# Attention over a graph with a row maximum found ahead: the first maximum block of a step moves between the score tiles of another

## The chip, the core and the metric

One core of a Trainium2 chip runs the whole program. The metric is the device time of one execution in microseconds; the time before is 2500.82, the median of three runs (2500.12 to 2504.42). In the names below PE is TensorE, DVE is VectorE, ACT is ScalarE, POOL is GpSimd and SP is SyncE, which only issues DMAs.

## What is computed

One layer of a graph network, 3327 nodes with 256 features: attention masked by the adjacency matrix, then a mixture of experts. The change touches the attention, which is this part of the reference:

```
adj = maximum(adjacency_matrix, eye(n))
keys, queries, values = (einsum('nj,hjk->hnk', node_matrix, W) for W in (Wks, Wqs, Wvs))    # 8 heads of 64
atts = einsum('hqk,hmk->hqm', queries, keys) / key_dim ** 0.5
atts = atts - 1e+16 * (1.0 - adj)[None, :, :]
atts = softmax(atts, axis=-1)
return einsum('hqm,hmk,hko->qo', atts, values, Wo)
x = x + gnn(layernorm(x)),   then   x = x + mixture_of_experts(layernorm(x))
```

## The kernel before

The program has three stages: `project` (queries, keys and values), `attend` and `mix` (the output projection and the experts). Nodes are padded to 26 tiles of 128, and 13 chunks of 256 queries.

`attend` does 13 chunks x 8 heads = 104 steps. A step computes one head's attention for one chunk. The scores stand with the keys on the partitions: 26 score tiles of 128 keys x 256 queries, each made of three matmuls into one piece of PSUM (L712 the product in fp16, L713 the low halves and the negated row maximum, L714 the mask). They are worked in eight parts (`GROUPS`, 4, 3, 3, 3, 3, 3, 3 and 4 tiles) with two score buffers. For each part ACT computes the exponential twice, as f32 (L641) and as fp16 (L643), DVE (POOL for part 3) subtracts the two for the low half (L555, L508), and PE weighs the values with both halves (L728 and L730, four matmuls a tile).

The row maximum has to be known before a step's first score. So it is found ahead, over two steps, in 14 maximum blocks of up to 512 keys, seven for each of the chunk's two query tiles: PE computes a block of plain scores into a ring of two PSUM halves (L691), DVE adds the mask and reduces (L542: the reduction, and a short read of its result that gives the ring half back). `WITH_GROUP` says which part of which step carries which block. After block 13 DVE takes the maximum (L547, L549), PE turns it into a row (`row_turn`, L699, into the same ring), ACT copies the row into the operand of L713 (`row_copy`, L633), and the ring is free for the blocks of the step after.

All orders are written out by hand, one program for each engine; each engine runs its own in order, and semaphores tie them. Those that matter here:

- A score part waits for ACT to be done with the part before the last (`probs_done`, L706); the first part of a step also for the row copy (`row_done`, L708) and for two loads.
- A low half (L554) waits for ACT's second exponential of its part. Weighing (L722) waits for the low half.
- Maximum blocks 0 and 1 wait for the two copies of the row turn (L688), since these read the ring; block b from 2 on waits for DVE to be done with block b - 2 (L690). Block 0 waits for its step's queries too in every other step (L771).

In part 6 (`g == 6`) of step s, PE runs the row turn of step s + 1, the four score tiles of part 7, block 0 of step s + 2, and the weighing of part 5. In part 7 it runs blocks 1 and 2, the four score tiles of part 0 of step s + 1, and the weighing of part 6. ACT makes the row copy ahead of the exponentials of part 6, DVE reduces block 0 ahead of the low half of part 6. In the rows below a step is told by the time of its row copy.

Of the kernel before, what the change touches and what calls it, by code (L numbers as in the profile page):

```python
# [365 lines left out]
def attend(nc, adj, adj_t, eye, q_dram, K, K2, V, spare, att_dram):  # L366


    with ExitStack() as ctx:
# [47 lines left out]
        def over_pairs(eng, pair_of_steps):  # L417

            def chunk(c, parity, last):
                with eng.Fori(0, PAIRS - 1) as pair:
                    pair_of_steps(c * H + pair * 2, c, pair, parity, parity, last)
                pair_of_steps(c * H + 2 * (PAIRS - 1), c, PAIRS - 1, parity, None if last else 1 - parity, last)

            with eng.Fori(0, CHUNKS // 2) as two:
                chunk(two * 2, 0, False)
                chunk(two * 2 + 1, 1, False)
            chunk(CHUNKS - 1, 0, True)  # L430

        def wait_low_half(eng, s, g):

            groups, done = (POOL_GROUPS, pool_lo_done) if g in POOL_GROUPS else (DVE_GROUPS, lo_done)
            eng.wait_ge(done, s * len(groups) + groups.index(g) + 3)
# [245 lines left out]
        @block.tensor  # L681
        def _(pe):
            def max_block(n, h, parity, b):

                tile, kb = divmod(b, MAXBLOCKS)
                cols = min(MAXCOLS, N - kb * MAXCOLS)
                if b < 2:
                    pe.wait_ge(row_done, n * 2 + b + 1)  # L688
                else:
                    pe.wait_ge(ring_free, n * 2 * MAXBLOCKS + b - 1)  # L690
                pe.matmul(ring[:, b % 2, 0:cols], Q[:, parity, h, tile * P:(tile + 1) * P],  # L691
                          K[:, h, kb * MAXCOLS:kb * MAXCOLS + cols], start=True, stop=True).then_inc(ring_full, 1)

            def row_turn(n):

                pe.wait_ge(neg_done, n + 1)
                for tile in range(2):
                    pe.wait_ge(ring_free, (n + 1) * 2 * MAXBLOCKS + tile - 1)
                    pe.matmul(ring[:, tile, 0:P], neg[:, tile, :], ident[:, :],  # L699
                              start=True, stop=True).then_inc(ring_full, 1)  # L700

            def score(s, u, h, parity, g, i):

                n, t = s * NG + g, FIRST[g] + i
                if i == 0:
                    pe.wait_ge(probs_done, n + 1)  # L706
                if i == 0 and g == 0:
                    pe.wait_ge(row_done, s * 2 + 4)  # L708
                    pe.wait_ge(q2_in[u], 8 * (s - u) + 16)
                    pe.wait_ge(k2_in[u], 8 * (s - u) + 16)  # L710
                o = scores[:, g % 2, i * C:(i + 1) * C]
                pe.matmul(o, K[:, h, t * P:(t + 1) * P], Q[:, parity, h, :], start=True, stop=False)  # L712
                pe.matmul(o, K2[:, u, t * P:(t + 1) * P], Q2[:, u, :], start=False, stop=False)  # L713
                last = pe.matmul(o, identb[:, :], masks[parity][:, 1, t * C:(t + 1) * C], start=False, stop=True)  # L714
                if i == GROUPS[g] - 1:
                    last.then_inc(scores_done, 1)

            def weigh(s, u, h, g, i):

                n, t = s * NG + g, FIRST[g] + i  # L720
                if i == 0:
                    wait_low_half(pe, s, g)  # L722
                if i == 0 and g == 0:
                    pe.wait_ge(out_copied, s + 1)
                for tile in range(2):
                    at = slice(i * C + tile * P, i * C + (tile + 1) * P)

                    pe.matmul(outp[:, u, tile, 0:VW], prob_hl[:, g % 2, HI, at], V[:, t, h, :],  # L728
                              start=(t == 0 and tile == 0), stop=False, skip_group_check=True)
                    last = pe.matmul(outp[:, u, tile, 0:DK + 1], prob_hl[:, g % 2, LO, at], V[:, t, h, 0:DK + 1],  # L730
                                     start=False, stop=(t == TILES - 1), skip_group_check=True)
                if i == GROUPS[g] - 1:
                    last.then_inc(used, 1)

            pe.sem_inc(scores_done, 1)
            pe.sem_inc(used, 2)
            pe.wait_ge(const_a, 1)
            pe.wait_ge(q_in, 32)

            for b in range(2 * MAXBLOCKS):  # L740
                max_block(0, 0, 0, b)
            row_turn(0)
            for g in (6, 7, 8):
                for b in WITH_GROUP[g][1]:
                    max_block(1, 1, 0, b)
                for i in range(GROUPS[g - 7]) if g > 6 else ():
                    score(0, 0, 0, 0, g - 7, i)

            def pair_of_steps(step, c, pair, parity, nxt, last):
                def the_step(ahead):  # L750

                    if ahead < 2:
                        return step + ahead, ahead, pair * 2 + ahead, parity
                    if nxt is None:
                        return None
                    return step + ahead, ahead % 2, (ahead - 2 if nxt != parity else pair * 2 + ahead), nxt

                for u in range(2):
                    s, _, h, _ = the_step(u)

                    for g in range(1, NG + 1):
                        ahead, blocks = WITH_GROUP.get(g, (0, ()))
                        other = the_step(u + ahead)
                        if g == 6 and the_step(u + 1):
                            row_turn(s + 1)

                        def max_blocks():
                            for b in blocks if other else ():
                                if b == 0 and ahead + u == 2:
                                    beyond = nxt != parity  # L770
                                    pe.wait_ge(q_in, 32 * (PAIRS * (c + 1) + 1) if beyond else 32 * (PAIRS * c + pair + 2))  # L771
                                max_block(other[0], other[2], other[3], b)

                        if g != 6:
                            max_blocks()
                        scored = the_step(u + (g + 1) // NG)
                        for i in range(GROUPS[(g + 1) % NG]) if scored else ():
                            score(scored[0], scored[1], scored[2], scored[3], (g + 1) % NG, i)
                        if g == 6:
                            max_blocks()  # L780
                        for i in range(GROUPS[g - 1]):
                            weigh(s, u, h, g - 1, i)

            pe.wait_ge(piece_done, 2 * H)
            over_pairs(pe, pair_of_steps)


# [698 lines left out]
```

## Time and profile before

| | |
|---|---|
| median of three runs | 2500.82 us (2500.12 to 2504.42) |
| profiled execution, its span | 2497.34 us, 2495.3 us |
| PE, PE weight loads, DVE, ACT, POOL busy | 2162.6, 1750.0, 1983.7, 1775.2, 510.8 us |
| score matmuls, three lines | 2704 each, 0.27 us as recorded |
| maximum blocks on PE (L691), their reductions on DVE (L542) | 1456 each |
| low halves on DVE (L555) | 728 |

The busy time of PE is an upper figure: records of matmuls that follow each other overlap, so how long one holds the engine is read from the distance of two starts. A group of the profile gathers all instructions of a line; the order within a step is in the timeline.

### The profile page before, as it was taken

The page shows a single profiled execution, that of the slowest core. Times are in us where ns is not written, and L with a number is a line of the kernel's source. Part 1 is how long each engine was busy: PE and PEld are TensorE (multiplying, and loading weights), DVE is VectorE, ACT ScalarE, POOL GpSimd, SP SyncE. Part 2 cuts the span into 40 slices and gives each one's busy share as a digit, 9 for nine tenths or more (in the row PEclk, how much of TensorE's full clock was granted, in tenths as well). Part 3 has the DMA queues.
Part 4 walks back from the last instruction along what each step waited for, and adds up shares of the span by engine and source line. Part 5 has one row for each costly group of instructions (what it writes and reads, how often), then busy time and mean ns, then how long its engine had stood idle before and what let it go on. Part 6 is the DMA issues. An engine that isn't in the chain of part 4 may idle for free. (4 is left out here: it accounts for less than half of the span.)

```text
span 2495.3 us, 76967 instructions
## 1 busy us (share of the span) xinstructions
PE 2162.6 (87%) x23837; PEld 1750.0 (70%) x23838; DVE 1983.7 (79%) x4548; ACT 1775.2 (71%) x2572; POOL 510.8 (20%) x510
## 2 busy tenths in 40 slices
PE   4959999999999999999999999999999976526993
PEld 2627777777777777777777777777777754415883
DVE  4638998899898898889998999888988957673445
ACT  2448888788887888888887888888888763312541
POOL 2001111111111111111111111111111118404772
PEclk9979999999999999999999999999999988757997
DMA  5762223222322232223332333223222125414666
GB/s 143 172 185 69 85 74 90 79 82 74 94 77 76 82 93 78 75 82 91 80 86 72 82 89 86 73 76 93 81 76 65 34 87 198 129 42 85 149 148 211
DMA packets 190039, 239.88 MB, mean 96 GB/s; under 512 B 78752, under 2 KB 146080, under 8 KB 189600
## 3 DMA queue, kind: packets, MB, share of 16 engines
q1 hardware_dynamic: 177488, 207.87, 31.2%
q0 software_dynamic: 8832, 26.22, 3.4%
q10 hardware_dynamic: 3536, 3.41, 0.4%
q8 instruction: 107, 1.75, 0.3%
q14 instruction: 76, 0.62, 0.1%
HBM read 141.09 MB, written 29.49 MB: 68 GB/s over the span
## 5 line engine op out<-in xcount | busy, mean ns | idle before, releaser
L641 ACT ACTIVATE prob<-scores 128x768 f32<-128x768 f32 (+1 forms) x832 | 725.6, 872 | 162.3 <-PE scores L714 140.1
L555 DVE TENSOR_TENSOR prob_hl<-prob,prob_hl 128x768 f16<-128x768 f32 (+1 forms) x728 | 750.7, 1031 | 9.3 <-ACT prob_hl L643 9.2
L712 PE MATMUL scores<-Q,K 128*128 (+1 forms) x2704 | 741.5, 274 | 14.0 <-issue 3.1
L713 PE MATMUL scores<-Q,K 128*128 128x256 f16 x2704 | 739.9, 274 | 0.0
L643 ACT ACTIVATE prob_hl<-scores 128x768 f16<-128x768 f32 (+1 forms) x832 | 727.5, 874 | 1.7 <-PE outp L730 1.7
L542 DVE CUSTOM_DVE_ANT_0 ring<-ring,mask 128x512 f32<-128x512 f32 (+1 forms) x784 | 498.6, 671 | 134.4 <-PE ring L691 125.9
L728 PE MATMUL outp<-V,prob_hl 128*128 (+1 forms) x5408 | 587.7, 222 | 2.5 <-DVE prob_hl L555 2.1
L691 PE MATMUL ring<-K,Q 128*128 (+2 forms) x1456 | 492.2, 372 | 92.5 <-DVE blockmax L542 45.8
L730 PE MATMUL outp<-V,prob_hl 128*128 (+1 forms) x5408 | 565.8, 194 | 0.0
L728 PEld LDWEIGHTS outp<-V,prob_hl 128*128 128x128 f16 x5408 | 493.6, 98 | 14.2 <-DVE prob_hl L555 3.0
L730 PEld LDWEIGHTS outp<-V,prob_hl 128*128 128x128 f16 x5408 | 484.6, 99 | 20.4
L542 DVE CUSTOM_DVE_ANT_0 ring<-ring,spare 128x512 f32<-128x512 f32 (+1 forms) x672 | 427.2, 671 | 74.5 <-PE ring L691 66.8
L714 PE MATMUL scores<-mask,identb 128*128 128x256 bf16 x1456 | 399.7, 274 | 0.0
L712 PEld LDWEIGHTS scores<-Q,K 128*128 (+1 forms) x2704 | 264.3, 98 | 119.3 <-issue 52.1
L714 PE MATMUL scores<-spare,identb 128*128 128x256 bf16 x1248 | 340.2, 273 | 0.0
L713 PEld LDWEIGHTS scores<-Q,K 128*128 128x128 f16 x2704 | 265.8, 98 | 42.9 <-issue 1.4
L519 POOL TENSOR_TENSOR out_sb<-out_sb 128x128 f32<-128x128 f32 x104 | 62.1, 597 | 1116.3 <-ACT out_sb L648 1116.3
L691 PEld LDWEIGHTS ring<-K,Q 128*128 (+1 forms) x1456 | 131.5, 97 | 217.7 <-issue 114.5
L508 POOL TENSOR_TENSOR prob_hl<-prob,prob_hl 128x768 f16<-128x768 f32 x104 | 171.2, 1646 | 486.4 <-ACT prob_hl L643 486.4
L542 DVE DVE_READ_ACCUMULATOR2_ANT blockmax<- 128x1 f32 x1456 | 204.7, 141 | 0.0
L714 PEld LDWEIGHTS scores<-mask,identb 128*128 128x128 bf16 x1456 | 143.4, 98 | 17.7
L714 PEld LDWEIGHTS scores<-spare,identb 128*128 128x128 bf16 x1248 | 122.1, 98 | 14.2
(181 smaller groups left out, 1954.3 us busy)
## 6 DMA issues: line engine op xcount, KB each, us to landing
K<-K SPq DMA_DIRECT2D x104, 416.0 KB, 3.9
stage<-in_adj SPq DMA_DIRECT2D x97, 416.0 KB, 3.3
stage<-in_adj_t SPq DMA_DIRECT2D x97, 416.0 KB, 4.1
stage<-in_we POOLq DMA_DIRECT2D x16, 512.0 KB, 5.1
q_dram<-qk SPq DMA_DIRECT2D x52, 128.0 KB, 2.4
K<-qk SPq DMA_DIRECT2D x52, 128.0 KB, 2.4
Q<-q_dram SPq DMA_DIRECT2D x104, 64.0 KB, 3.3
att_dram<-att SPq DMA_DIRECT2D x52, 128.0 KB, 2.2
```

Of the source, the lines that this page charges most:

```text
L508: g.tensor_tensor(prob_hl[:, i, LO, 0:cols], prob[:, i, 0:cols], prob_hl[:, i, HI, 0:cols], ALU.subtract).then_inc(pool_lo_done, 1)
L519: g.tensor_tensor(o[:, :, 0:DK], o[:, :, 0:DK], o[:, :, DK + 1:VW], ALU.add).then_inc(att_sum, 1)
L542: v.tensor_tensor_reduce(r, r, masks[parity][:, 0, bass.ds(tile * N + kb * MAXCOLS, cols)], 1.0, -3e38, ALU.add, ALU.max, blockmax[:, tile ...
L555: v.tensor_tensor(prob_hl[:, g % 2, LO, 0:cols], prob[:, g % 2, 0:cols], prob_hl[:, g % 2, HI, 0:cols], ALU.subtract).then_inc(lo_done, 1)
L641: a.activation(prob[:, g % 2, 0:cols], scores[:, g % 2, 0:cols], ACT.Exp)
L643: a.activation(prob_hl[:, g % 2, HI, 0:cols], scores[:, g % 2, 0:cols], ACT.Exp).then_inc(probs_done, 1)
L691: pe.matmul(ring[:, b % 2, 0:cols], Q[:, parity, h, tile * P:(tile + 1) * P], K[:, h, kb * MAXCOLS:kb * MAXCOLS + cols], start=True, stop= ...
L712: pe.matmul(o, K[:, h, t * P:(t + 1) * P], Q[:, parity, h, :], start=True, stop=False)
L713: pe.matmul(o, K2[:, u, t * P:(t + 1) * P], Q2[:, u, :], start=False, stop=False)
L714: last = pe.matmul(o, identb[:, :], masks[parity][:, 1, t * C:(t + 1) * C], start=False, stop=True)
L728: pe.matmul(outp[:, u, tile, 0:VW], prob_hl[:, g % 2, HI, at], V[:, t, h, :], start=(t == 0 and tile == 0), stop=False, skip_group_check=True)
L730: last = pe.matmul(outp[:, u, tile, 0:DK + 1], prob_hl[:, g % 2, LO, at], V[:, t, h, 0:DK + 1], start=False, stop=(t == TILES - 1), skip_g ...
```

## The change

In part 6 the call that issues the maximum block stands inside the loop over the score tiles, behind the second of the four, where it stood behind the loop. Nothing else is different.

```diff
                         for i in range(GROUPS[(g + 1) % NG]) if scored else ():
                             score(scored[0], scored[1], scored[2], scored[3], (g + 1) % NG, i)
-                        if g == 6:
-                            max_blocks()
+                            if g == 6 and i == 1:
+                                max_blocks()
                         for i in range(GROUPS[g - 1]):
                             weigh(s, u, h, g - 1, i)
```

The order of PE's instructions shows it. In the first step of a pair (here with the second mask buffer, `spare`), the third and fourth score tile of part 7 and block 0 stood like this; ISA and REGISTER_ALU are the sequencer's own work, waits among it, ahead of the matmul of the same line:

```order
L712 ISA
L712 MATMUL scores<-Q,K 128x256
L713 MATMUL scores<-Q,K 128x256
L714 MATMUL scores<-spare,identb 128x256
L712 ISA
L712 MATMUL scores<-Q,K 128x256
L713 MATMUL scores<-Q,K 128x256
L714 MATMUL scores<-spare,identb 128x256
L771 ISA
L688 REGISTER_ALU
L691 ISA x2
L691 MATMUL ring<-K,Q 128x512
```

The same place on PE now:

```order
L771 ISA
L688 REGISTER_ALU
L691 ISA x2
L691 MATMUL ring<-K,Q 128x512
L712 ISA
L712 MATMUL scores<-Q,K 128x256
L713 MATMUL scores<-Q,K 128x256
L714 MATMUL scores<-spare,identb 128x256
L712 ISA
L712 MATMUL scores<-Q,K 128x256
L713 MATMUL scores<-Q,K 128x256
L714 MATMUL scores<-spare,identb 128x256
```

The block's matmul, its register work and both its waits (L771, L688) went ahead of six score matmuls. In the second step of a pair the block comes without L771; the piece of PE's difference where it goes in, between the second and the third tile:

```order
 L713 MATMUL scores<-Q,K 128x256
 L714 MATMUL scores<-mask,identb 128x256
+L688 REGISTER_ALU
+L691 ISA
+L691 REGISTER_ALU
+L691 MATMUL ring<-K,Q 128x512
 L712 REGISTER_ALU
 L712 MATMUL scores<-Q,K 128x256
```

The same four rows are gone behind the fourth tile. DVE, ACT, POOL and SP have the same rows in the same order as before.

## Rows read from the trace of the kernel before

**Rows 1.** The page's 40 slices: PE's busy tenths, its granted clock

```profile
PE   4959999999999999999999999999999976526993
...
PEclk9979999999999999999999999999999988757997
```

**Rows 2.** By stage: us; busy (x count) of PE, PEld, DVE, ACT, POOL; PEclk, DMA

```profile
800.00:1200.00 400.00, 383.12 (x4471) 310.89 (x4469) 358.84 (x870) 339.97 (x475) 60.81 (x69) 1.00 0.30 82
```

**Rows 3.** Waits over the attention steps: who for whom, us, times, longest

```profile
DVE ring L542 <- PE ring L691: 175.9, 172, 3.3
ACT prob L641 <- PE scores L714: 139.6, 226, 3.4
...
PEld ring L691 <- DVE blockmax L542: 82.6, 218, 1.3
```

**Rows 4.** Timeline of DVE in one step: start, length, engine, line, [idle before]

```profile
1004.73 0.96 DVE L555 TENSOR_TENSOR prob_hl<-prob,prob_hl 128x768 f16<-128x768 f32 x1
1007.04 0.70 DVE L542 CUSTOM_DVE_ANT_0 ring<-ring,spare 128x512 f32<-128x512 f32 x1 [1.35 <-PE ring L691]
...
1007.66 0.95 DVE L555 TENSOR_TENSOR prob_hl<-prob,prob_hl 128x768 f16<-128x768 f32 x1
```

**Rows 5.** Timeline of PE, same step: row turn, score tiles, blocks 0 to 2

```profile
1005.05 0.28 PE L699 MATMUL ring<-ident,neg 128*128 128x128 f16 x2
...
1005.86 0.27 PE L712 MATMUL scores<-Q,K 128*128 x1
...
1006.41 0.27 PE L714 MATMUL scores<-spare,identb 128*128 128x256 bf16 x1
1006.52 0.38 PE L691 MATMUL ring<-K,Q 128*128 x1
1006.73 0.22 PE L728 MATMUL outp<-V,prob_hl 128*128 x1
...
1007.26 0.38 PE L691 MATMUL ring<-K,Q 128*128 x1
1007.94 0.39 PE L691 MATMUL ring<-K,Q 128*128 x1 [0.30 <-DVE blockmax L542]
1008.45 0.28 PE L712 MATMUL scores<-Q,K 128*128 x1
...
1009.66 0.27 PE L714 MATMUL scores<-spare,identb 128*128 128x256 bf16 x1
```

**Rows 6.** Timeline of ACT, same step: row copy, parts 6 and 7, next step

```profile
1005.31 0.44 ACT L633 ACTIVATE Q<-ring 64x128 f16<-64x128 f32 x2 [0.62 <-PE ring L699]
...
1006.48 0.81 ACT L643 ACTIVATE prob_hl<-scores 128x768 f16<-128x768 f32 x1
1007.17 1.03 ACT L641 ACTIVATE prob<-scores 128x1024 f32<-128x1024 f32 x1
...
1010.05 1.02 ACT L641 ACTIVATE prob<-scores 128x1024 f32<-128x1024 f32 x1 [0.93 <-PE scores L714]
```

**Rows 7.** Timeline of ACT and DVE later in that step: part 2

```profile
1015.95 0.82 ACT L643 ACTIVATE prob_hl<-scores 128x768 f16<-128x768 f32 x1
...
1016.66 0.14 DVE L542 DVE_READ_ACCUMULATOR2_ANT blockmax<- 128x1 f32 x1
1016.80 0.96 DVE L555 TENSOR_TENSOR prob_hl<-prob,prob_hl 128x768 f16<-128x768 f32 x1
```

**Rows 8.** Timelines of ACT and DVE, two other steps: row copy, low half, next copy

```profile
1022.96 0.44 ACT L633 ACTIVATE Q<-ring 64x128 f16<-64x128 f32 x2 [0.83 <-PE ring L699]
...
1025.27 0.95 DVE L555 TENSOR_TENSOR prob_hl<-prob,prob_hl 128x768 f16<-128x768 f32 x1
...
1079.86 0.44 ACT L633 ACTIVATE Q<-ring 64x128 f16<-64x128 f32 x2 [0.62 <-PE ring L699]
...
1082.54 0.95 DVE L555 TENSOR_TENSOR prob_hl<-prob,prob_hl 128x768 f16<-128x768 f32 x1
...
1097.96 0.44 ACT L633 ACTIVATE Q<-ring 64x128 f16<-64x128 f32 x2 [0.60 <-PE ring L699]
```

## The prediction, made before the run

> **What bounds the kernel now.** I went from the coarse views to the fine ones. The utilisation slices come first: the attention stage fills the middle of the span with PE at 9 and PEclk at 9 in nearly every slice [rows 1]. The table by stage says what a 9 is there: in 400 us PE is busy 383.1, DVE 358.8, ACT 340.0, at a granted clock of 1.00, the 2.4 GHz level [rows 2]. No engine is full: three engines at 96, 90 and 85% that hand work to each other in a ring. Then the price is not in the busy times but in the waits, so the list of waits is next [rows 3]: over the 104 attention steps DVE waits 175.9 us for ring blocks from PE, ACT 139.6 us for scores, and PE's weight loads for ring blocks 82.6 us for DVE. PE and DVE each wait for the other, which means a round trip between them.
>
> The timeline of one step shows the trip [rows 4 to 6]. I name the events by the step's sixth and seventh part:
> - PE turns the row maximum at 1005.05; ACT starts the row copy at 1005.31, two copies together 0.44 us long.
> - PE runs the four score tiles, twelve matmuls of 0.11, from about 1005.2 (the seventh at 1005.86); the last starts at 1006.41. Then comes maximum block 0 at 1006.52, and the weighing matmuls from 1006.73.
> - DVE starts its low half of part 5 at 1004.73 and is done by 1005.69. It stands still for 1.35 us until block 0's reduction starts at 1007.04, which is 0.52 after PE's block. It ends at 1007.66, and the low half of part 6 follows at once.
> - PE issues block 1 at 1007.26. Block 2 needs the ring half that DVE gives back with block 0's result, and starts only at 1007.94, 0.68 after block 1; the first score tile of the next step follows 0.51 later, at 1008.45.
> - ACT runs out of work and waits 0.93 us for these scores, to 1010.05.
>
> So one late matmul, block 0, is waited for by DVE directly, by PE through block 2 and by ACT through the scores behind that. Does the step's length hang on it? The trace holds a trial of its own [rows 4, 6, 8]: in the step that starts at 1079.86 DVE's low half of part 6 starts 2.68 after the row copy, in the one at 1005.31 it is 2.35. The first lasts 18.10 us to the next row copy, the second 17.65. DVE 0.33 late, the step 0.45 longer: the delay passes on in full. Both steps are the first of their pair, so their code is alike.
>
> **What the change moves.** No instruction is added or taken away. One matmul of 128x512, with its load of weights, its register work and its two waits (on Q's load and on the row copy) moves ahead of two score tiles on PE. The order of DVE, ACT, POOL and SP is the same, and no DMA is passed. It happens in 102 steps: the last two have no next step but one.
>
> *Block 0 and its reduction.* Six matmuls stand behind it now that stood ahead: 1005.86 to 1006.52 is 0.66 [rows 5]. Block 0 goes out near 1005.86, provided that its wait is met: the first of the two row copies ends at half of 0.44, near 1005.53 [rows 6], 0.33 ahead. DVE's reduction starts at 1006.38 instead of 1007.04; it was idle there, so nothing is pushed aside. It ends at 1007.00.
>
> *DVE's next instruction finds a new wait.* The low half of part 6 needs ACT's second exponential of that part, which ends at 1006.48 + 0.81 = 1007.29 [rows 6], and that hangs on the row copy, not on block 0. How fast DVE answers ACT is to be read later in the step: ACT ends at 1015.95 + 0.82 = 1016.77, DVE starts at 1016.80, 0.03 later [rows 7]. So the low half can start at 1007.32, not before; it started at 1007.66. Of 0.66 gained by block 0, 0.34 is left here and the other 0.32 becomes a wait for ACT.
>
> That gap differs by step. ACT's end lies 1.98 after the row copy in every step. The step at 1022.96: 1025.27 - 1024.94 - 0.03 = 0.30. The step at 1079.86: 1082.54 - 1081.84 - 0.03 = 0.67 [rows 8]. The same subtraction in each of the 102 steps gives 0.29 to 0.31 in 32 of them, 0.31 to 0.45 in 64 and 0.66 to 0.74 in six; together 38.2 us, 0.37 a step. That is DVE's share.
>
> *PE's block 2 and the next step's scores.* The ring half is free at about 1007.14 in place of 1007.80 (the reduction's end and a read of 0.14 as in [rows 7]). PE is then busy with weighing until block 1 at 1007.26, which does not move, since the matmuls ahead of it are the same ones. Block 2 follows at one block's length, 0.21 (1006.52 to 1006.73 [rows 5]): 1007.47, not 1007.94. Its followers wait one after another, also for part 6 on ACT (1007.29), and the first score then comes near 1007.9, against 1008.45: 0.47 to 0.54 earlier. ACT, which idles 0.93 there, takes all of it.
>
> *The two tiles that are pushed back.* The last score tile of part 7 ends one block later, 0.21. The scores are seen by ACT 0.39 after their last matmul starts (1009.66 to 1010.05 [rows 5, 6]), so 1006.41 + 0.21 + 0.39 = 1007.01. ACT is at work until 1007.17. The cover is 0.37 before and 0.16 after; if it were gone, ACT would begin part 7 late, but the low half of part 7 has 0.3 to spare and ACT 0.93. Cost nothing.
>
> *The rest of the step.* DVE has 0.34 less to go, ACT and PE some 0.5. Where DVE runs without a gap from part 6 to the row maximum, the step gets 0.3 shorter. Where DVE waits for ACT on the way, as for the low half at 1016.80 (free at 1016.66, 0.14 idle [rows 7]), DVE catches up by that, since ACT comes 0.5 earlier. Followed through the step at 1005.31, with the same durations, the next row turn comes 0.47 earlier; through the step at 1022.96, 0.29.
>
> **Bounds and sum.** From below: the poorest step's gain everywhere, 102 x 0.29 = 30 us. From above: the whole move of the scores everywhere, 102 x 0.54 = 55 us. Between them I take DVE's 38.2 and a tenth of it for the steps in which it catches up: 42 us, nearer to DVE's figure because DVE is the one that runs without a gap. The profiled execution took 2497.34 us, 2.04 around its span: 2455.3 after. It stands 3.5 us under the median of the runs, 2500.82; measured like the median, 2459. A change of 0.2%, 5 us, is what a measurement of this kernel can tell from none.
>
> **The rivals.**
> *No change.* The wait moves to ACT's exponential in full and the round trip is bound elsewhere, by PE: at 383.1 of 400 us busy it has little room. For it: PE's share. Against it: a matmul's records overlap (0.27 long, 0.11 apart [rows 5]), so 383.1 is not 96% of the array's time, and the late step of the trace would then have been caught up. Time 2501; 0.07.
>
> *Half of it.* Register work for block 0 in the middle of the tiles opens gaps of 0.1 to 0.2 in the stream of matmuls, or the seventh part's scores reach ACT late. At 0.15 a step, 15 us back: 2474; 0.09.
>
> *Slower: PE stands at block 0's wait.* PE takes its matmuls in program order. In the middle of the tiles the block has 0.66 less of work ahead of it; if the row copy is seen later than 1005.86, two score tiles and twelve weighing matmuls stand behind the wait too, where before only the weighing did. Up to 0.66 of such a wait block 0 would still come no later than today, and the scores would be paid with it; beyond that all is loss. If the wait hung on a release 0.9 late, 0.24 x 102 = 25 us: 2525. Against it: the copies follow the row turn by 0.26 in this step and take 0.44 in all, and the wait needs the first alone [rows 5, 6]; 0.33 to spare. 0.04.
> The Trainium skill, "TensorE: Matmul & The Clock Gate", Part 2, states the rule that speaks against the change: the queue pulls weight loads ahead, but matmuls themselves stay in program order. By that rule an early wait costs all that is queued behind it; by the rows it is met before PE gets there, so the rule and the forecast differ only if the row copy is late.
>
> **How the numbers follow.** The forecast has 0.80, with its own range of 2446 (55 us) to 2471 (30 us) on the median's footing; half of it 0.09, no change 0.07, slower 0.04. The range reaches over the half case to 2480. Faster by over 0.2%: the forecast, and nearly all of the half case, 0.88; same 0.07; slower 0.05.
>
> **What would show it.** Right: in DVE's waits the 1.35 before block 0 falls to about 0.7 and a new wait of about 0.3 for ACT stands before the low half of part 6; PE's block 2 follows block 1 at 0.21; ACT's 0.93 before the next step's scores falls to about 0.4; most row copies stand 16.9 to 17.4 apart. Wrong: score tiles three and four do not follow block 0 at 0.21; ACT waits for scores before part 7; steps as long as now with DVE's gap merely moved to a later place; or a granted clock under 1.00 in the attention stage.

## The result: 2438.84 us, and the profile after

| | before | after |
|---|---|---|
| median (runs) | 2500.47 us (2496.85 to 2504.42, 4) | 2438.84 us (2437.75 to 2445.3, 4) |
| profiled execution, span | 2497.34, 2495.3 us | 2437.75, 2435.5 us |

The ratio is 0.9759, 95% interval 0.9736 to 0.9781: 61.6 us less, where 42 had been forecast and 55 was the most that I allowed.

The head of the page and its slices, of the kernel after:

```profile
span 2435.5 us, 76967 instructions
...
PE 2147.7 (88%) x23837; PEld 1745.8 (72%) x23838; DVE 1982.6 (81%) x4548; ACT 1775.9 (73%) x2572; POOL 536.2 (22%) x510
...
PE   3959999999999999999999999999999956517993
...
PEclk9979999999999999999999999999999978658997
```

Against [rows 1] the picture is the same with a little less air in it; PE's clock is as it was. The stage table of after, columns as in [rows 2]:

```profile
800.00:1200.00 400.00, 392.05 (x4605) 320.13 (x4601) 369.46 (x898) 350.50 (x490) 67.44 (x70) 1.00 0.31 84
```

In equal 400 us PE is now busy 392.1 against 383.1, DVE 369.5 against 358.8, ACT 350.5 against 340.0. All three got denser together: the same work in less time. Where the time came from, the list of waits over the attention steps shows:

```profile
DVE ring L542 <- PE ring L691: 111.0, 208, 3.2
...
ACT prob L641 <- PE scores L714: 75.9, 214, 2.8
PEld ring L691 <- DVE blockmax L542: 70.2, 221, 1.3
...
DVE prob_hl L555 <- ACT prob_hl L643: 8.1, 43, 0.2
```

DVE's wait for ring blocks fell from 175.9 to 111.0 us, ACT's for scores from 139.6 to 75.9, against [rows 3]. The wait of DVE for ACT is new, and small.

The timeline of the same step of the program as in [rows 4 to 6], now with its row copy at 977.64. PE first, from the row turn to the next step's first score:

```profile
977.38 0.28 PE L699 MATMUL ring<-ident,neg 128*128 128x128 f16 x2
...
978.14 0.27 PE L714 MATMUL scores<-spare,identb 128*128 128x256 bf16 x1
978.25 0.38 PE L691 MATMUL ring<-K,Q 128*128 x1
978.46 0.27 PE L712 MATMUL scores<-Q,K 128*128 x1
...
979.01 0.27 PE L714 MATMUL scores<-spare,identb 128*128 128x256 bf16 x1
...
979.65 0.59 PE L691 MATMUL ring<-K,Q 128*128 x2
980.18 0.28 PE L712 MATMUL scores<-Q,K 128*128 x1
```

Block 0 stands between the tiles, 0.11 after the second and 0.21 ahead of the third; the register work left no gap. Blocks 1 and 2 (the row of two) follow each other at 0.21, and the first score is 0.32 behind block 2 (0.35 in the medians of the table below), where 0.51 lay before [rows 5]. DVE and ACT in the same step:

```profile
978.77 0.70 DVE L542 CUSTOM_DVE_ANT_0 ring<-ring,spare 128x512 f32<-128x512 f32 x1 [0.70 <-PE ring L691]
979.39 0.14 DVE L542 DVE_READ_ACCUMULATOR2_ANT blockmax<- 128x1 f32 x1
979.65 0.96 DVE L555 TENSOR_TENSOR prob_hl<-prob,prob_hl 128x768 f16<-128x768 f32 x1
```

```profile
977.64 0.44 ACT L633 ACTIVATE Q<-ring 64x128 f16<-64x128 f32 x2 [0.62 <-PE ring L699]
...
978.81 0.81 ACT L643 ACTIVATE prob_hl<-scores 128x768 f16<-128x768 f32 x1
979.50 1.03 ACT L641 ACTIVATE prob<-scores 128x1024 f32<-128x1024 f32 x1
...
981.78 1.02 ACT L641 ACTIVATE prob<-scores 128x1024 f32<-128x1024 f32 x1 [0.33 <-PE scores L714]
...
994.70 0.44 ACT L633 ACTIVATE Q<-ring 64x128 f16<-64x128 f32 x2 [0.83 <-PE ring L699]
...
1012.18 0.44 ACT L633 ACTIVATE Q<-ring 64x128 f16<-64x128 f32 x2 [0.84 <-PE ring L699]
```

DVE's gap ahead of block 0 is 0.70 (1.35 in [rows 4]); the low half of part 6 starts at 979.65, 0.03 after ACT's end at 978.81 + 0.81 = 979.62, as foretold, and only 0.12 after the read of block 0's result. ACT waits 0.33 for the next scores in place of 0.93, and the next row copy comes after 17.06 us; 17.65 before [rows 6, 8].

To see what the whole gain hangs on, I measured every step from one row turn to the next and sorted them: 77 ordinary steps, 19 at a chunk's turn (the last two of a chunk; DVE mends the next mask's diagonal there, and the expectations call them steps with a mend), and five at the turn of the outer loop, which last 20 to 23 us. Medians, in us after the row turn:

| | ordinary, before | after | chunk's turn, before | after |
|---|---|---|---|---|
| block 0's reduction starts (DVE) | 2.04 | 1.40 | 1.96 | 1.30 |
| low half of part 6 starts (DVE) | 2.66 | 2.26 | 2.57 | 2.27 |
| block 2 (PE) | 2.94 | 2.48 | 2.77 | 2.38 |
| next step's first score (PE) | 3.45 | 2.83 | 3.15 | 2.60 |
| length of the step, mean | 17.54 | 16.95 | 17.57 | 17.24 |

An ordinary step got 0.60 shorter, as much as its first score moved (0.62), and half as much again as the low half of part 6 (0.40). A step at a chunk's turn got 0.33 shorter, about as much as the low half moved (0.30), with the scores 0.55 earlier. The sum: 77 x 0.597 = 46.0 us, 19 x 0.326 = 6.2 us, the five turns 112.3 to 105.2 = 7.1 us, about 1 us in the first step and the last, which stand in neither class; 60.3 us from the first row turn to the last. The turns are told of at the end: those 7 us can't be put down to the change.

A single step at a chunk's turn stands in the rows of ACT above: 994.70 to 1012.18 is 17.48 us, and 17.78 before.

### The profile page after: what moved, and what is told of

It is laid out like the page before. It is cut to its first block and busy times, and to the rows that moved or that the text cites. A ratio compares the mean times of both kernels' runs of the same rounds, so it can differ in the third digit from the quotient of the medians.

```text
span 2435.5 us, 76967 instructions
## 1 busy us (share of the span) xinstructions
PE 2147.7 (88%) x23837; PEld 1745.8 (72%) x23838; DVE 1982.6 (81%) x4548; ACT 1775.9 (73%) x2572; POOL 536.2 (22%) x510
## 5 line engine op out<-in xcount | busy, mean ns | idle before, releaser
L691 PE MATMUL ring<-K,Q 128*128 (+2 forms) x1456 | 478.1, 370 | 57.5 <-ACTq L658 24.8
L519 POOL TENSOR_TENSOR out_sb<-out_sb 128x128 f32<-128x128 f32 x104 | 86.2, 829 | 1059.1 <-ACT out_sb L648 1059.1
```

The costliest lines, as they stand in the source:

```text
L519: g.tensor_tensor(o[:, :, 0:DK], o[:, :, 0:DK], o[:, :, DK + 1:VW], ALU.add).then_inc(att_sum, 1)
```

## The experiments

Two theories, from the table. **A, the score chain:** in ordinary steps the length follows the next step's first score, by way of ACT's exponentials and the low halves that wait for them; the low half of part 6 sets it only at a chunk's turn. **B, the DVE chain,** on which my sum had rested: the length follows the low half of part 6 throughout, and what is over comes from elsewhere. Ten kernels; each ratio is against runs of the kernel before in the same session. "Ordinary" and "chunk's turn" are the classes of the table.

**1. Block 0 one tile later.** It moves block 0 and the scores and leaves the low half nearly where it is.

```diff
-                            if g == 6 and i == 1:
+                            if g == 6 and i == 2:
```

> The changed kernel, with block 0 behind the third score tile in place of the second. Theory A (the step's length follows the next step's first score, which follows block 0 through the ring half and block 2; DVE's low half of part 6 sets it only in the 18 or so steps in which DVE also mends the mask): block 0's reduction comes 0.33 later than in the changed kernel, about 1.46 after the row copy, the first score 0.33 later, about 2.87, and some 78 steps are 0.33 longer: 2465 us, 26 of the 61 us lost. Theory B (the length follows DVE's low half of part 6, which waits for ACT): that low half starts at 2.07 in place of 2.01, so 0.06 in 102 steps, 6 us: 2445 us.

Measured: 2464.87 us, ratio 0.9865 (0.9849 to 0.9882). Low half of part 6 at 2.34 (0.08 later than in the changed kernel), first score at 3.14 (0.31 later), ordinary steps 17.22, 0.27 longer. At a chunk's turn, where the low half stays at 2.27, the first score comes 0.23 later and the step stays at 17.26. As A has it in both classes, and against B: for 0.08 of the low half the ordinary step would not pay 0.27.

**2. Block 0 ahead of all four tiles.**

```diff
-                        if g != 6:
-                            max_blocks()
+                        max_blocks()
...
-                            if g == 6 and i == 1:
-                                max_blocks()
```

> Block 0 ahead of all four score tiles of part 7, right behind the row turn, so that PE has to stand at its wait for the row copy. It tests the rival in which an early wait costs all that is queued behind it. Theory A: PE stands from about 0.1 before the row copy's start to 0.45 after it, the tiles, the weighing, blocks 1 and 2 and the next step's scores all come about 0.5 later than in the changed kernel, the first score at 3.05, which is near the kernel before (3.14): 2480 us, nearly back. Theory B: the low half of part 6 still starts at 2.01, only the low half of part 7 comes 0.1 late: 2450 us. The rival in its strong form, in which such a wait costs more than the move gives: over 2500 us.

Measured: 2481.09 us, 0.9931 (0.9914 to 0.9947). PE stands until block 0 leaves at 0.80 after the row turn; the tiles start at 1.03 in place of 0.19, the first score at 3.30. The low half starts at 2.26, exactly as in the changed kernel, and yet 42 of the 61 us are gone. This is the price of the slower rival: real, but even this far forward it eats only part of the gain. The Trainium skill, "TensorE: Matmul & The Clock Gate", Part 2, says that matmuls stay in program order whatever the queue does with weight loads; this trace agrees, the tiles wait 0.84 us behind a matmul that is not theirs.

**3. Block 0 behind the first tile.**

```diff
-                            if g == 6 and i == 1:
+                            if g == 6 and i == 0:
```

> The changed kernel, with block 0 behind the first score tile. In the run with none ahead, block 0 left PE 0.80 after the row turn in ordinary steps, held by the row copy; here PE gets to it 0.52 after the row turn, so it stands 0.28, and the three tiles behind it and the next step's first score come some 0.1 to 0.2 later than in the changed kernel. Theory A: about 0.1 in the 77 ordinary steps: 2445 to 2452 us beside 2439. Theory B (low half of part 6, which stays at ACT's end): no change, 2439 us.

Measured: 2448.13 us, 0.9806 (0.9786 to 0.9826). Block 0 leaves at 0.80, held by the row copy as in the run before, and 0.85 in the changed kernel: it gains 0.05 and the tiles behind it lose 0.28. First score 2.97 (2.83), ordinary steps 17.04 (16.95), the low half unmoved at 2.26. As A expects. The 0.80 is not the row copy alone: in the step after the row turn at 983.14 of this run the first copy ends at 983.67 and block 0 starts at 983.94, 0.27 later, with two register instructions of PE's sequencer between; at a chunk's turn, where none stands there, block 0 leaves at 0.59. Two tiles ahead, PE arrives at 0.85, just behind both.

**4. Scores later, first try: block 2 twice.**

```diff
+                for _ in range(1 if b == 2 else 0):
+                    pe.matmul(ring[:, b % 2, 0:cols], Q[:, parity, h, tile * P:(tile + 1) * P],
+                              K[:, h, kb * MAXCOLS:kb * MAXCOLS + cols], start=True, stop=True)
                 pe.matmul(ring[:, b % 2, 0:cols], Q[:, parity, h, tile * P:(tile + 1) * P],
```

> The kernel before, with the matmul of block 2 issued twice into the same ring half: 0.21 us more of PE work between block 2 and the next step's first score, with nothing else moved and DVE's reduction of block 2 not yet due. Theory A: the scores come 0.21 later and most steps follow, 60 to 85 of them: 2513 to 2518 us. Theory B: DVE runs without a gap, the delay is absorbed: 2500 to 2504 us.

Measured: 2500.6 us, 1.0005 (0.9996 to 1.0015). For the ordinary steps it says nothing between A and B, since the scores did not move: first score 3.45, as before. (At a chunk's turn they came 0.06 later, and those steps took 0.07 more.) PE's timeline, the two block 2 and the score:

```profile
1007.18 0.39 PE L692 MATMUL ring<-K,Q 128*128 x1 [0.30 <-DVE blockmax L542]
1007.40 0.38 PE L694 MATMUL ring<-K,Q 128*128 x1
1007.70 0.28 PE L715 MATMUL scores<-Q,K 128*128 x1
```

The first of the two left 0.52 before the first score, and 0.51 without the second in [rows 5]: 0.21 us of matmul fell into a gap in which PE's array was free. What fills the gap in the trace is five register and wait instructions of PE's sequencer between block 2 and the first score, 0.09 to 0.11 apart, one after another once block 2's own wait has been met.

**5. Scores later, second try:** the first score tile's first product, three times more, behind that gap.

```diff
+                for _ in range(3 if g == 0 and i == 0 else 0):
+                    pe.matmul(o, K[:, h, t * P:(t + 1) * P], Q[:, parity, h, :], start=True, stop=True)
                 pe.matmul(o, K[:, h, t * P:(t + 1) * P], Q[:, parity, h, :], start=True, stop=False)
```

> The kernel before, with three more matmuls of 0.11 ahead of the next step's first score tile (the tile's first product computed four times into the same place), since the doubled block 2 went into a gap in which PE waited anyway: block 0, DVE and blocks 1 and 2 stay, the scores come 0.33 later. Theory A (the next step's scores set the length of the ordinary steps): 0.33 in most of the 77 ordinary steps, none in the steps with a mend, 20 to 27 us: 2518 to 2525 us beside a kernel before of 2498. Theory B (DVE's low half of part 6 sets it): absorbed, 2498 to 2502 us.

Measured: 2531.24 us, 1.0131 (1.0114 to 1.0148): 34 us more, 0.34 in every ordinary step. ACT and DVE of one step, the one of [rows 4 to 6]:

```profile
1018.62 0.44 ACT L633 ACTIVATE Q<-ring 64x128 f16<-64x128 f32 x2 [0.62 <-PE ring L699]
...
1023.67 1.02 ACT L641 ACTIVATE prob<-scores 128x1024 f32<-128x1024 f32 x1 [1.24 <-PE scores L716]
...
1036.58 0.44 ACT L633 ACTIVATE Q<-ring 64x128 f16<-64x128 f32 x2 [0.83 <-PE ring L699]
```

```profile
1020.94 0.95 DVE L555 TENSOR_TENSOR prob_hl<-prob,prob_hl 128x768 f16<-128x768 f32 x1
```

The low half is where it was, 2.32 after the row copy (2.35 in [rows 4, 6]), ACT waits 1.24 for the scores where it waited 0.93, and the step takes 17.96 instead of 17.65. B is refuted for the kernel before. A missed in one point: the steps at a chunk's turn took the 0.33 too (17.90 against 17.57). There the score chain reaches DVE by another way. The mend of the diagonal (L564) waits for the piece of the mask that ACT makes after the exponentials of part 1 (L626). One such step, in the kernel before and then in this run:

```profile
1031.66 1.00 ACT L626 ACTIVATE mask<-stage,lift 128x832 bf16<-128x832 f32 x1
1032.85 0.22 DVE L564 TENSOR_TENSOR mask<-mask,diag 128x128 bf16 x1
```

```profile
1045.61 1.00 ACT L626 ACTIVATE mask<-stage,lift 128x832 bf16<-128x832 f32 x1
1046.79 0.22 DVE L564 TENSOR_TENSOR mask<-mask,diag 128x128 bf16 x1
```

Twelve of the nineteen steps hold this mend; of the other seven, six meet ACT at the low half of part 2, as ordinary steps do. In the twelve the mend starts, in the median, 0.20 after the piece before and 0.18 after it when the piece holds it up (here and in runs 2, 4, 9 and 10). So before the change these twelve had about 0.02 of slack against later scores, and after it about 0.27: run 1's 0.23 fits in there, and of run 2's 0.47 a good 0.2 comes through.

**6. DVE later, scores unmoved.**

```diff
+        idle = sb("idle", [P, P], BF16)
...
                             block_max(s + ahead, nxt if beyond else parity, b)
+                            if b == 0:
+                                v.tensor_tensor(idle[:, :], diag[:, :], diag[:, :], ALU.max)
```

> The kernel before, with an idle elementwise operation of 128x128 bf16 on DVE (some 0.2 us) between block 0's reduction and the low half of part 6; the ring half is given back as early as before, so that the scores do not move. Theory A: most steps have 0.1 to 0.2 of slack in DVE's chain, only the steps that mend the mask pay in full: 4 to 8 us, 2505 to 2508 us. Theory B: 0.2 in each of 102 steps, 20 us: 2520 us.

Measured: 2495.92 us, 0.9989 (0.9980 to 0.9999).

```profile
1002.81 0.70 DVE L543 CUSTOM_DVE_ANT_0 ring<-ring,spare 128x512 f32<-128x512 f32 x1 [1.32 <-PE ring L694]
1003.43 0.14 DVE L543 DVE_READ_ACCUMULATOR2_ANT blockmax<- 128x1 f32 x1
1003.43 0.22 DVE L608 TENSOR_TENSOR idle<-diag 128x128 bf16<-128x128 bf16 x1
1003.56 0.95 DVE L556 TENSOR_TENSOR prob_hl<-prob,prob_hl 128x768 f16<-128x768 f32 x1
```

```profile
1001.11 0.44 ACT L636 ACTIVATE Q<-ring 64x128 f16<-64x128 f32 x2 [0.62 <-PE ring L702]
...
1018.59 0.44 ACT L636 ACTIVATE Q<-ring 64x128 f16<-64x128 f32 x2 [0.68 <-PE ring L702]
```

The operation holds DVE 0.13 (1003.43 to 1003.56); the low half of part 6 starts 0.11 later in ordinary steps, 0.14 at a chunk's turn. The step shown takes 17.48 (17.65 before); ordinary steps on the mean 17.49 against 17.54, not longer; but that mean mixes two kinds: in every other step the scores came 0.10 earlier than in the kernel before, for a reason that stays open, and the step was 0.12 shorter. The 39 ordinary steps in which the scores stayed (0.01 later) are the clean trial: low half 0.15 later, step 0.02 longer. Steps at a chunk's turn: 17.67 against 17.57, longer by 0.11 where the low half lost 0.14. Each class follows its own chain, as A has it. A's total, 4 to 8 us more, did not come (2 us less did): the operation held DVE for 0.13 and not the 0.2 that I had reckoned with, and the earlier scores took away what it cost.

**7. Scores earlier, block 0 where it was.** The kernel before; of the first score's waits, the three that are long met (row copy, two loads) are put ahead of blocks 1 and 2, in a function `operands`. No matmul moves.

```diff
-                if i == 0 and g == 0:
-                    pe.wait_ge(row_done, s * 2 + 4)
-                    pe.wait_ge(q2_in[u], 8 * (s - u) + 16)
-                    pe.wait_ge(k2_in[u], 8 * (s - u) + 16)
...
+                        if g == 7 and scored:
+                            operands(scored[0], scored[1])
                         if g != 6:
                             max_blocks()
```

> The kernel before, block 0 behind all four tiles, with the first score's three met waits ahead of blocks 1 and 2: the next step's first score alone comes earlier, by 0.1 to 0.15 in the 77 ordinary steps and hardly in the 19 with a mend, and the low half of part 6 does not move. Theory A: the ordinary steps get 0.1 shorter, 5 to 12 us: 2486 to 2492 us beside 2497. Theory B: no change, 2496 to 2498 us.

Measured: 2478.45 us, 0.9925 (0.9913 to 0.9937), 18 us less, more than A's figure. PE, ACT and DVE in the same step:

```profile
999.36 0.39 PE L691 MATMUL ring<-K,Q 128*128 x1 [0.30 <-DVE blockmax L542]
999.58 0.27 PE L708 MATMUL scores<-Q,K 128*128 x1
```

```profile
996.70 0.44 ACT L633 ACTIVATE Q<-ring 64x128 f16<-64x128 f32 x2 [0.62 <-PE ring L699]
...
1001.17 1.02 ACT L641 ACTIVATE prob<-scores 128x1024 f32<-128x1024 f32 x1 [0.66 <-PE scores L710]
...
1014.09 0.44 ACT L633 ACTIVATE Q<-ring 64x128 f16<-64x128 f32 x2 [0.83 <-PE ring L699]
```

```profile
999.08 0.95 DVE L555 TENSOR_TENSOR prob_hl<-prob,prob_hl 128x768 f16<-128x768 f32 x1
```

The first score follows block 2 by 0.22 (0.51 in [rows 5]), ACT's wait is 0.66, the low half starts 2.38 after the row copy, no earlier than before, and the step takes 17.39 against 17.65. Over the ordinary steps the first score came 0.27 earlier and the step got 0.22 shorter; at a chunk's turn nothing (17.55). So the score chain's part alone, without block 0's move, is worth time, where B expects none.

**8. The same waits early in the changed kernel.**

> The changed kernel, with the first score's three waits that are long met (row copy, the two loads) ahead of block 1 and block 2, so that between block 2's wait and the first score less of PE's register work stands. Prediction's figure was that 0.51 lies between block 2 and the first score; 0.35 is left in the changed kernel. Theory A: the first score comes 0.1 earlier; DVE's chain, which now sets the pace nearly as often, stays, so 0 to 8 us: 2431 to 2439 us. Theory B: no change, 2439 us.

Measured: 2434.58 us, 0.9750 (0.9733 to 0.9766). First score 0.13 earlier (2.70), ordinary steps 0.06 shorter (16.89), the low half unmoved. Half of the score's move arrives: after the change both chains end nearly together. The time is 4 us below the changed kernel's, and the runs do not overlap (2434.25 to 2436.63, against 2437.75 to 2445.3); but against the kernel before of their own sessions the two ratios, 0.9750 and 0.9759, lie well within each other's intervals. That it is the faster of the two is not shown by the times, only by the 0.06 of its ordinary steps.

**9. ACT's second exponential of part 6 earlier.** In the changed kernel the row copy goes between the two exponentials.

```diff
-                            row_copy(s + 1, 1 - u)
-                        exponents(s, g)
+                        exponents(s, g, (lambda: row_copy(s + 1, 1 - u)) if g == 6 and more else None)
```

> The changed kernel, with ACT's row copy between the two exponentials of part 6 in place of ahead of both, so that the second exponential ends some 0.6 sooner and DVE's low half of part 6 waits for block 0's reduction again: it starts about 0.15 earlier against the row turn; the first scores do not gain, or lose up to 0.1 where the row copy comes later. Theory A: the ordinary steps stay or get 0.1 longer, the 19 steps with a mend get 0.15 shorter: 2436 to 2445 us. Theory B: 0.15 in each of 102 steps: 2424 us.

Measured: 2455.87 us, 0.9828 (0.9812 to 0.9844), worse than either theory said.

```profile
986.39 0.81 ACT L641 ACTIVATE prob<-scores 128x768 f32<-128x768 f32 x1
987.22 0.44 ACT L633 ACTIVATE Q<-ring 64x128 f16<-64x128 f32 x2
```

ACT does not get to the row copy in time: it starts the exponential at 986.39 and the copy at 987.22, 0.57 after the row turn where 0.26 is usual. Block 0 leaves 0.26 later in ordinary steps, the first score 0.24, the step is 0.23 longer. At a chunk's turn ACT is 0.2 less late (0.37): there the scores stay, the low half comes 0.35 earlier and the step gets 0.18 shorter. The expectation had overlooked how much ACT is late; the ordinary steps again follow the score. At a chunk's turn the low half's gain is not paid in full, since the score chain ends it: the mend stands 0.18 behind ACT's piece of the mask, the distance at which that piece holds it up (run 5).

**10. Both, the split only at a chunk's turn.**

> The changed kernel with the first score's three met waits ahead of blocks 1 and 2 (as in the run before, 2434.6 us) and, in the last pair of a chunk alone, the row copy between ACT's two exponentials of part 6. In the run that split it everywhere, the 19 ordinary-length steps with a mend got 0.18 shorter, since the low half of part 6 came 0.35 earlier there, and all others 0.23 longer. Theory A with that split by kind of step: 19 x 0.18 and as much in the five turns, 3 to 5 us: 2430 to 2432 us. If the low half of part 6 does not set even these steps: 2434 to 2435 us.

Measured: 2434.65 us, 0.9753 (0.9739 to 0.9768), no better than the eighth, and where I had put it if the low half did not set even these steps (2434 to 2435 us). The classes say otherwise: the steps at a chunk's turn did get 0.19 shorter (17.25 to 17.07), 3.6 us in 19 of them, but the five turns of the outer loop add up to 110.4 us in this profile and to 106.0 in that of the eighth. In the total what the split is worth is hidden by them.

## Why the prediction was wrong

- *Round trip over block 0 and its new place:* right. The reduction starts 0.64 earlier (0.66 foretold), the wait for the row copy is met when PE arrives, the two later tiles cost nothing, no gap opened in the stream. *Its cover, "0.33 to spare":* too large. I had counted to the end of the row copy and not the register work behind the wait; block 0 can leave at 0.80 (run 3) and PE arrives at 0.85, so in ordinary steps 0.05 is spare. It was enough, by luck.
- *The new wait of DVE for ACT:* right. The low half of part 6 starts 0.03 behind ACT's exponential in nearly every step, and moved by 0.38 on the mean of the 96 steps outside the loop's turns (0.37 foretold). In the list of waits it shows 8.1 us only, in 43 steps: the read of block 0's result, 0.14, lies in that time, which I had not taken off, and the short rests do not appear there. Counted in the trace from the start of the read, it is 26 us, 0.25 a step.
- *The first score's move, "0.47 to 0.54 earlier":* too small; 0.61 on the mean. Block 2 came where I put it (0.45 earlier), but I kept nearly the whole gap of 0.51 between block 2 and the score. That gap starts with block 2's wait, not with its matmul. Now the wait is met while PE still weighs, the register work runs during that, and 0.32 to 0.35 is left (runs 4 and 7 show what the gap is).
- *"I take DVE's 38.2 and a tenth of it ... because DVE is the one that runs without a gap":* this is the step that failed. DVE did have gaps, up to 0.15, where the low halves of parts 1, 2 and 4 wait for ACT, and I had shown one of them [rows 7]. There the two chains meet: in the kernel before, the low half of part 2 starts within 0.05 of the end of ACT's exponential in 72 of the 77 ordinary steps, and in 6 of the 19 at a chunk's turn. Runs 5, 6 and 7 take the two apart in the kernel before: 0.33 on the scores costs 0.34 a step, 0.15 on the low half costs 0.02 in the 39 ordinary steps in which the scores stayed, 0.27 off the scores alone gains 0.22. I should have summed by the score chain for an ordinary step, and kept DVE's figure for the steps at a chunk's turn, where 0.29 was 0.30. That alone would not have reached the result: with the scores' move as I had it, 0.47 to 0.54, the sum would have been some 44 to 50 us. Another 4 to 10 us are the mis-sized move of the point above, and about 5 are the turns of the outer loop, which the next section tells of.
- *The trial in the trace of before* (the step at 1079.86) moved low half and scores together, by 0.33 and 0.42; it proved that the trip counts, not which of its two arms does. I read it for one.
- *The range* ended at 2446 because its lower end used the 0.54.
- *No change, half of it, slower:* none came. Put one tile or two too early, the block costs 9 and 42 us of the gain (runs 3 and 2).

## What stays open

The five turns of the outer loop sum to 112.3 us in the profile before and 105.2 after. In the ten other profiles they sum to 106 to 112: 106 to 109 in runs 1, 2, 3 and 8, which have block 0 early, but 110 to 111 in runs 9 and 10, which have it too, and 109 to 112 where it is late. About 7 of the 60 us are therefore not shown to be the change's (a gain like that of the other steps at a chunk's turn would be 1.6); the medians of the sessions, which put the kernel before at 2496.4 to 2500.5, leave 4 us of room besides. I did not try to hold these turns still.

## What to carry to other kernels

When a late instruction is waited for by two engines, follow both arms to the place where they meet again, and sum by the arm that the other one waits for there, however short that wait is: 0.03 us of waiting names it. A wait ahead of a matmul costs its place in PE's queue too: waits that are long met belong ahead of the one that is not, since the register work behind an unmet wait comes on top of it. Before a delay is put in to test a chain, look whether it falls into a gap.

## What the hardware showed that I had not expected

- Between a met wait on PE and the first matmul five register and wait instructions later lie 0.5 us in an ordinary step, in which the array takes another 0.21 us matmul for nothing (run 4); with three of the waits moved ahead it is 0.22 (run 7).
- POOL's addition of the two halves of the output (L519), which no edit touched, took 829 ns on the mean after and 597 before. Its median goes from 462 ns (run 5) to 960 (run 8) over the other profiles, 876 in run 7, where block 0 did not move. It is off the path; the cause is open.
- A turn of the outer loop costs 3 to 6 us over an ordinary step, different in each turn and each profile.
